# One convolution, two engines: VectorE takes all eight taps of a decoder layer's causal convolution from PSUM, and a query copy moves ahead of the silu steps

## The chip, the cores and the metric

The kernel runs on the 8 NeuronCores of one Trainium2 chip. Each core works on its own input (a batch entry and a half of its tokens and channels) and no core talks to another. The metric is the device time in microseconds of the slowest core of an execution.

## The reference

One decoder layer on x of shape (4, 256, 256) with a context of shape (4, 256, 128), in three blocks, each with a residual and a layer norm:

```
# attention: 16 query heads, 8 key/value heads, head size 128, RMS norm on q and k, masked softmax
q, k, v = x @ Wq.T, x @ Wk.T, x @ Wv.T
q, k = rms_norm(q, q_norm_w), rms_norm(k, k_norm_w)
x = layernorm(x + softmax(mask(q @ k.T * scale)) @ v @ Wo.T)
# a selective state space block on the context, gated by x
xc = in_proj_w @ ctx.T                          # 256 channels x 256 tokens
xc = causal_conv(xc, conv_w, 4 taps) + conv_b   # depthwise: each channel has its own 4 taps
u  = xc * sigmoid(xc)                           # silu
dt_low, Bm, Cm = split(x_proj_w @ u)
dt = softplus(dt_proj_w @ dt_low + dt_b)
state = state * exp(dt * A) + dt * u * Bm       # scanned over the tokens, 16 states a channel
x = layernorm(x + (sum(state * Cm) + D * u) * silu(x))
# feed forward with ternary weights and 8-bit activations
x = layernorm(x + quantized_relu2(x @ tern(c_fc)) @ tern(c_proj))
```

The change touches the line with causal_conv alone, and the order of a copy beside the silu.

## The kernel before

The kernel is written engine by engine: one instruction stream for each of TensorE (pe), VectorE (dve), ScalarE (act), GpSimd (pool) and SyncE (sp, which issues all DMAs). Order within a stream is the order of the code, and streams meet only at semaphores. Channels lie on the 128 partitions, so the 256 channels of the convolution are two halves (i = 0 and 1), each a tile of 128 x 256.

The attention goes in 8 steps s, one key/value head with its two query heads in each. A step on TensorE: `project(s, t)` for two token tiles t into PSUM bank PA; the two halves are copied out by ScalarE and VectorE (`take_qkv`); ScalarE sums squares (`squares`), forms the inverse norms (`inverse_norms`) and, in the first two steps, scales k (`scale_k`; later VectorE's `take_k`); `transpose_qk(s)` turns q and k into PB, from where `take_qT` and `take_kT` copy them; `scores(s)` writes PC; VectorE takes the row maximum, ScalarE the exponentials, GpSimd normalizes, TensorE transposes the probabilities and multiplies by v. The steps are staggered: scores of s stand beside the projection of s + 2. The weights of steps 1 to 4 are split into a high and a low part, so that the projection can be done as three cheaper products: ScalarE and VectorE split step 1 (lines 610 and 796), GpSimd steps 2 to 4 (`split_weights`, lines 444 and 447). The state space block's work is put between these steps by hand.

The order at the start, around the change:

- TensorE: warm-up products; the input projection of the context into PC (line 1248, channels half 1 first); warm-up; `project(0)`, `project(1)`, `transpose_qk(0)`; then it waits until the convolution has been read out of PC; `project(2, 0)`, `scores(0)` into the same PC, `low_rank` (needs u of both halves), `project(2, 1)`, `transpose_qk(1)`.
- ScalarE: the high part of x (line 601); the four tap products of half 1 from PC into `taps`, a view of the probabilities' tile (line 607); the high part of the weights of step 1 (line 610); `take_qkv(0)`; squares, with `silu_magnitude(0)` (the absolute value of conv, line 615) between them; `inverse_norms(0)`; `scale_k(0)`; `take_qkv(1)`; `silu_magnitude(1)`; two exponentials (line 634); `take_qT(0)` (line 519); two logarithms (line 638); the exponential of A_log (line 639); squares of step 1, with the two last exponentials of the silu (line 643) between them.
- VectorE: the low part of x (line 781); the four taps of half 0 from PC (lines 788 and 792, each a multiply and an add into conv); the low part of the weights of step 1 (line 796); `take_qkv(0)`; three sums of the tap products of half 1, from SBUF to SBUF (line 804); `take_qkv(1)` (line 772); `take_kT(0)` (line 819); the silu's exponent (line 876); u (line 882); the row maximum of step 0 (line 835).
- GpSimd: from the time that the weights of step 2 have landed, it splits those of steps 2 and 3 without a pause.

Semaphores: `tap_ready` counts ScalarE's products, `tap_added` the taps of half 0, `half_conv` the sums of half 1; TensorE waits for `tap_ready` and `tap_added` ahead of `project(2, 0)`.

Of the kernel before, what the change touches and what calls it, by code (L numbers as in the profile page):

```python
# [5 lines left out]
B, L, HID = 4, 256, 256  # L6
# [5 lines left out]
DI, NS, RANK, TAPS = 256, 16, 8, 4  # L12
# [3 lines left out]
DC = DI // P  # L16
# [37 lines left out]
def decoder_layer(nc, x, xT, ctxT, params, dt_projT, w_qkvT, w_oT, c_fc, c_projT, out):  # L54
# [8 lines left out]
    ALU = mybir.AluOpType  # L63
    ACT = mybir.ActivationFunctionType
# [3 lines left out]
    with ctx:  # L68
        def sb(name, shape, dt=f32):
            return ctx.enter_context(nc.sbuf_tensor(name, shape, dt))  # L70

        def sem(name):
            return ctx.enter_context(nc.semaphore(name))
# [21 lines left out]
        cw_sb = par_of["conv_w"].rearrange("p (c k) -> p c k", c=DC)  # L95
        cb_sb, dtb_sb, d_sb = par_of["conv_b"], par_of["dt_b"], par_of["d_skip"]
# [16 lines left out]
        conv = sb("conv", [P, DC, L])  # L113
# [30 lines left out]
        probs = sb("probs", [P, 2, LT, REP, L])  # L144
# [1 line left out]

        attnT = sb("attnT", [P, HEADS, L])

        taps = probs[:, 0].rearrange("p t j l -> p (t j) l")


        x1 = sb("x1", [P, LT, HID])

# [38 lines left out]
        PC = ctx.enter_context(nc.psum_tensor("PC", [P, 2, 512], f32))  # L192
# [9 lines left out]
        par_in = sem("par_in")  # L202
# [16 lines left out]
        wqk_ready = sem("wqk_ready")  # L219

        in_done = sem("in_done")
        tap_added = sem("tap_added")
        silu_abs = sem("silu_abs")
        silu_exp = sem("silu_exp")
        silu_ln = sem("silu_ln")
# [31 lines left out]
        w_high = sem("w_high")  # L257
        w_split = sem("w_split")
        first_split = sem("first_split")
        tap_ready = sem("tap_ready")  # L260
        half_conv = sem("half_conv")
        ssq_ready = sem("ssq_ready")
        ln_ready = sem("ln_ready")
        rinv_ready = sem("rinv_ready")
# [103 lines left out]
        def reach(eng, s, value):  # L368

            if value > 0:  # L370
                eng.wait_ge(s, value)
# [113 lines left out]
        def _(act):  # L485
            nc.scalar.preload_act_table_set("natural_log_exp_and_others")

            def take_qkv(s):

                reach(act, pv_done, s - 2)  # L490
                act.wait_ge(proj_done, s * LT + 1)
                nc.scalar.activation(qkv[:, s % 3, 0], PA[:, 0, :], ACT.Copy).then_inc(qkv_ready[0], 1)
# [24 lines left out]
            def take_qT(s):  # L517
                act.wait_ge(qkT_done, s + 1)
                nc.scalar.activation(qT[:, :], PB[:, 0, :], ACT.Copy).then_inc(qT_ready, 1)  # L519
# [80 lines left out]
            act.wait_ge(xT_in, 16)  # L600
            nc.scalar.activation(xT_parts[0][:, :, :], xT_sb[:, :, :], ACT.Copy).then_inc(x_split, 1)

            act.wait_ge(par_in, 16)
            act.wait_ge(in_done, 1)
            for k in range(TAPS):
                bias = cb_sb[:, 1:2] if k == 0 else 0.0
                nc.scalar.activation(taps[:, k], PC[:, 1, k:k + L], ACT.Identity, bias=bias,
                                     scale=cw_sb[:, 1, k:k + 1]).then_inc(tap_ready, 1)
            act.wait_ge(w_in[WHOLE], 16)
            nc.scalar.activation(w_parts[0][:, WHOLE % 2], w_sb[:, WHOLE], ACT.Copy).then_inc(first_split, 1)  # L610
            take_qkv(0)

            def silu_magnitude(i):
                act.wait_ge((tap_added, half_conv)[i], (TAPS, TAPS - 1)[i])
                nc.scalar.activation(sig[:, i], conv[:, i], ACT.Abs).then_inc(silu_abs, 1)

            def scale_k(s):
                act.wait_ge(rinv_ready, s + 1)
                for t in range(LT):
                    r = t * (REP + 1) + REP  # L620
                    k = qkv[:, s, t, REP * HD:(REP + 1) * HD]
                    last = nc.scalar.activation(k, k, ACT.Copy, scale=rinv[:, s, r:r + 1])
                last.then_inc(k_norm_ready, 1)

            squares(0, 0)
            silu_magnitude(0)
            squares(0, 1)
            inverse_norms(0)
            scale_k(0)
            take_qkv(1)  # L630
            silu_magnitude(1)
            for i in range(DC):
                act.wait_ge(silu_abs, i + 1)
                nc.scalar.activation(sig[:, i], sig[:, i], ACT.Exp, scale=-1.0).then_inc(silu_exp, 1)
            take_qT(0)
            for i in range(DC):
                act.wait_ge(silu_exp, i + 1)
                nc.scalar.activation(sig[:, i], sig[:, i], ACT.Ln, bias=1.0).then_inc(silu_ln, 1)
# [93 lines left out]
            for t in range(LT):  # L732
                nc.scalar.activation(gate[:, t], PA[:, t, 0:OWN], ACT.Exp, scale=gate_scale[:, t:t + 1],
                                     bias=gate_bias[:, t:t + 1]).then_inc(gate_exp, 1)
# [11 lines left out]
                                 scale=PART_SCALE).then_inc(part1_ready, 1)  # L746
# [15 lines left out]
        def _(dve):  # L762
# [5 lines left out]
            def take_qkv(s):  # L768
# [12 lines left out]
            nc.vector.tensor_tensor(xT_parts[1][:, :, :], xT_sb[:, :, :], xT_parts[0][:, :, :].bitcast(f32),  # L781
                                    ALU.subtract).then_inc(x_split, 1)

            dve.wait_ge(in_done, DC)
            for k in range(TAPS):
                src = PC[:, 0, k:k + L]
                if k == 0:
                    nc.vector.tensor_scalar(conv[:, 0], src, cw_sb[:, 0, 0:1], cb_sb[:, 0:1], ALU.mult, ALU.add)\
                        .then_inc(tap_added, 1)
                else:  # L790
                    dve.wait_ge(tap_added, k)
                    nc.vector.scalar_tensor_tensor(conv[:, 0], src, cw_sb[:, 0, k:k + 1], conv[:, 0],
                                                   ALU.mult, ALU.add).then_inc(tap_added, 1)

            dve.wait_ge(first_split, 1)
            nc.vector.tensor_tensor(w_parts[1][:, WHOLE % 2], w_sb[:, WHOLE], w_parts[0][:, WHOLE % 2].bitcast(f32),
# [1 line left out]

            take_qkv(0)

            for k in range(1, TAPS):
                dve.wait_ge(tap_ready, k + 1)
                reach(dve, half_conv, k - 1)
                nc.vector.tensor_tensor(conv[:, 1], taps[:, 0] if k == 1 else conv[:, 1], taps[:, k], ALU.add)\
                    .then_inc(half_conv, 1)

            def take_k(s):

# [301 lines left out]
        def _(pe):  # L1110
# [146 lines left out]
            pe.wait_ge(flag_ready, LT)  # L1257
            transpose_qk(0)

            pe.wait_ge(tap_ready, TAPS)  # L1260
            pe.wait_ge(tap_added, TAPS)

            project(2, 0)

# [71 lines left out]
            for h, bank in enumerate((PA[:, 1, :], PB[:, 0, :])):  # L1336
                pe.wait_ge(act_q_ready, h + 1)
                for c in range(FC // 2):
                    k = h * FC // 2 + c
# [83 lines left out]
```

## Time and profile before

| | before |
|---|---|
| median of 2 runs | 125.5 us (125.42 to 125.57) |
| the profiled execution | 125.29 us, its slowest core's span 123.5 us |
| spans of the 8 cores | 122.5 to 123.5 us |
| TensorE busy (share of the span) | 110.6 us (90%) |
| ScalarE busy | 96.1 us (78%) |
| VectorE busy | 92.7 us (75%) |
| GpSimd busy | 39.5 us (32%) |

The span runs from the first to the last instruction of a core; 1.8 us of the profiled execution's time lie around it. Busy time of TensorE includes warm-up products. "Idle before, and who ended it" stands in brackets behind a row of a timeline; times there are microseconds from the span's start. A row with "x3" is a run of three instructions and its time is that of the run.

### The profile page before, as it was taken

What the parts mean: (1) busy time and instruction counts of PE and PEld (TensorE: products, weight loads), DVE (VectorE), ACT (ScalarE), POOL (GpSimd) and SP (SyncE); (2) the same over time, 40 slices, a digit from 0 to 9 for tenths busy, and PEclk for the clock granted to TensorE, in tenths of its full rate; (3) what the DMA queues carried; (4) which work ended last, traced back from release to release, by engine and by line L of the source; (5) the groups of instructions that cost most, each with busy time, mean ns of one, the idle gap of its engine ahead of it and who ended that gap; (6) DMA issues with size and microseconds to landing.
All of it is one profiled execution on the core that took longest, in us unless ns stands there. A gap on an engine that the chain in (4) does not pass through costs nothing. (4 is left out here: it accounts for less than half of the span.)

```text
span 123.5 us, 2081 instructions; the slowest of 8 cores (122.5 to 123.5 us)
## 1 busy us (share of the span) xinstructions
PE 110.6 (90%) x682; PEld 79.6 (64%) x682; DVE 92.7 (75%) x163; ACT 96.1 (78%) x300; POOL 39.5 (32%) x53
## 2 busy tenths in 40 slices
PE   6977987999599999699999998999999999999940
PEld 6874564667468676456557546767868989875820
DVE  0053895854998989998995898297599989976841
ACT  4074859999997989896999979998799579971711
POOL 5200896029452050025037009006400953400000
PEclk9999999999999999999999999999999999999997
DMA  3899284506799699815005004000000000000001
GB/s 106 121 270 349 48 325 170 172 8 145 88 301 240 176 297 332 316 65 165 8 0 170 0 5 170 0 0 0 0 8 0 3 0 0 0 8 0 0 0 42
DMA packets 3835, 12.69 MB, mean 103 GB/s; under 512 B 456, under 2 KB 880, under 8 KB 3696
## 3 DMA queue, kind: packets, MB, share of 16 engines
q1 hardware_dynamic: 3824, 12.55, 35.1%
q8 instruction: 5, 0.08, 0.2%
q14 instruction: 6, 0.05, 0.1%
HBM read 12.40 MB, written 0.16 MB: 102 GB/s over the span
## 5 line engine op out<-in xcount | busy, mean ns | idle before, releaser
L458 POOL TENSOR_SCALAR probs<-probs,rsinv 128x256 f32<-128x256 f32 x24 | 13.0, 560 | 37.9 <-DVE rsinv L955 37.9
L859 DVE TENSOR_TENSOR_SCAN st<-dA,dBu 128x1024 f32<-128x1024 f32 x8 | 19.1, 2392 | 0.6 <-ACT dA L580 0.4
L1163 PE MATMUL PC<-kT,qT 128*128 128x256 f32 x64 | 18.0, 403 | 1.0 <-ACT qT L519 0.9
L565 ACT ACTIVATE probs<-PC,nbias,rinv 128x256 f32<-128x256 f32 x32 | 17.6, 562 | 1.3 <-DVE nbias L830 0.7
L1114 PE MATMUL PD<-warm 128*128 128x128 bf16 x238 | 16.1, 231 | 1.2 <-DVE warm L763 1.0
L1114 PEld LDWEIGHTS PD<-warm 128*128 128x128 bf16 x238 | 15.2, 105 | 2.2 <-DVE warm L763 1.0
L1123 PE MATMUL PA<-w_sb,xT_sb 128*128 128x512 f32 x32 | 15.0, 595 | 1.4 <-DMA w_sb<-in_w_qkvT 1.4
L499 ACT ACTIVATE square<-qkv 128x128 bf16<-128x128 f32 x48 | 14.3, 303 | 2.2 <-DVE qkv L772 2.0
L1222 PE MATMUL PA<-wo_sb,attnT 128*128 128x256 f32 x64 | 15.1, 381 | 0.0
L580 ACT ACTIVATE dA<-dt,A 128x255 f32<-128x255 f32 x32 | 13.7, 506 | 0.8 <-DVE st L859 0.8
L1163 PEld LDWEIGHTS PC<-kT,qT 128*128 128x128 f32 x64 | 10.1, 190 | 6.3 <-issue 1.4
L1222 PEld LDWEIGHTS PA<-wo_sb,attnT 128*128 128x128 f32 x64 | 11.9, 190 | 2.5 <-issue 1.0
L468 POOL TENSOR_TENSOR y_acc<-y_acc,prod 128x512 f32<-128x512 f32 x6 | 9.7, 1613 | 11.3 <-DVE prod L870 11.3
L1203 PE MATMUL PD<-pT,qkv 128*128 128x512 f32 x28 | 13.2, 593 | 0.0
L835 DVE TENSOR_REDUCE PB<-PC 128x4 f32<-128x1024 f32 x7 | 8.6, 1231 | 4.2 <-PE PC L1165 4.2
L1123 PEld LDWEIGHTS PA<-w_sb,xT_sb 128*128 128x128 f32 x32 | 5.8, 190 | 7.2 <-issue 7.2
L1153 PE MATMUL PB<-ident,qkv 128*128 128x128 f32 x48 | 6.7, 276 | 2.9 <-DVE qkv L813 2.6
L499 ACT ACTIVATION_READ_ACCUMULATOR square<-qkv 128x1 f32 x48 | 9.2, 192 | 0.0
L1153 PEld LDWEIGHTS PB<-ident,qkv 128*128 128x128 f32 x48 | 5.3, 142 | 5.6 <-issue 5.5
L341 DVE TENSOR_TENSOR dBu<-du,b_all 128x1024 f32<-128x1024 f32 x7 | 8.5, 1217 | 0.1
L1186 PE MATMUL PD<-ident,probs 128*128 128x128 f32 x60 | 8.0, 275 | 0.6 <-POOL probs L458 0.6
L1186 PEld LDWEIGHTS PD<-ident,probs 128*128 128x128 f32 x60 | 6.6, 140 | 1.9 <-POOL probs L458 1.3
(161 smaller groups left out, 209.8 us busy)
## 6 DMA issues: line engine op xcount, KB each, us to landing
w_sb<-in_w_qkvT SPq DMA_DIRECT2D x8, 512.0 KB, 6.4
b_all<-b_scratch SPq DMA_DIRECT2D x4, 512.0 KB, 10.8
wo_sb<-in_w_oT SPq DMA_DIRECT2D x1, 2048.0 KB, 20.0
c_all<-c_scratch SPq DMA_DIRECT2D x4, 256.0 KB, 11.0
w_sb<-in_c_fc SPq DMA_DIRECT2D x2, 512.0 KB, 12.5
w_sb<-in_c_projT SPq DMA_DIRECT2D x2, 512.0 KB, 3.8
xT_sb<-in_xT SPq DMA_DIRECT2D x1, 256.0 KB, 5.3
x_sb<-in_x SPq DMA_DIRECT2D x1, 256.0 KB, 19.9
```

The costliest lines, as they stand in the source:

```text
L458: last = nc.gpsimd.tensor_scalar(probs[:, s % 2, t, j], probs[:, s % 2, t, j], rsinv[:, s % 2, t * REP + j:t * REP + j + 1], 1.0, ALU.mult ...
L499: last = nc.scalar.activation(square[:, t, j], qkv[:, s % 3, t, j * HD:(j + 1) * HD], ACT.Square, accum_out=ssq[:, s % 2, r:r + 1])
L565: last = nc.scalar.activation(probs[:, s % 2, t, j], PC[:, t, j * L:(j + 1) * L], ACT.Exp, bias=nbias[:, s % 2, k:k + 1], scale=rinv[:, s ...
L580: last = nc.scalar.activation(dA[:, k % 2, n, 1:], dt[:, i, 1:], ACT.Exp, scale=A[:, i, q * SN + n:q * SN + n + 1])
L859: nc.vector.tensor_tensor_scan(st[:, :, :].rearrange("p n l -> p (n l)"), dA[:, k % 2].rearrange("p n l -> p (n l)"), dBu[:, k % 2].rearra ...
L1114: nc.tensor.matmul(PD[:, 1, 0:P], warm[:, :], warm[:, :], start=True, stop=True)
L1123: last = nc.tensor.matmul(PA[:, t, :], xT_sb[:, c, tokens], w_sb[:, s % RING, c], start=(c == 0), stop=(c == HC - 1))
L1153: last = nc.tensor.transpose(dst[:, t * P:(t + 1) * P], qkv[:, s % 3, t, j * HD:(j + 1) * HD], ident[:, :])
L1163: nc.tensor.matmul(PC[:, t, j * L:(j + 1) * L], qT[:, j * L + t * P:j * L + (t + 1) * P], kT[:, :], start=True, stop=False)
L1186: last = nc.tensor.transpose(probsT(s, c)[:, j * L + t * P:j * L + (t + 1) * P], probs[:, s % 2, t, j, c * P:(c + 1) * P], ident[:, :])
L1203: last = nc.tensor.matmul(PD[:, 0, :], qkv[:, s % 3, c, (REP + 1) * HD:], pT[:, c], start=(c == 0), stop=(c == LT - 1))
L1222: last = nc.tensor.matmul(PA[:, t, 0:HID], attnT[:, h, tokens], wo_sb[:, h], start=False, stop=(h == HEADS - 1))
```

## The change

VectorE forms all four taps of both halves straight from PC. Half 1's first two taps stand ahead of the low part of the weights of step 1 (line 796), the other two behind `take_qkv(0)`, where the three sums stood. The four tap products on ScalarE, the three sums on VectorE, the view `taps` and two semaphores go. ScalarE's `take_qT(0)` moves from behind the silu's first exponentials to a place ahead of `silu_magnitude(1)`. TensorE waits for all taps of both halves ahead of `project(2, 0)`.

```diff
-        taps = probs[:, 0].rearrange("p t j l -> p (t j) l")
...
-        tap_added = sem("tap_added")
+        tap_added = [sem(f"tap{i}_added") for i in range(DC)]
...
-            act.wait_ge(par_in, 16)
-            act.wait_ge(in_done, 1)
-            for k in range(TAPS):
-                bias = cb_sb[:, 1:2] if k == 0 else 0.0
-                nc.scalar.activation(taps[:, k], PC[:, 1, k:k + L], ACT.Identity, bias=bias,
-                                     scale=cw_sb[:, 1, k:k + 1]).then_inc(tap_ready, 1)
             act.wait_ge(w_in[WHOLE], 16)
             nc.scalar.activation(w_parts[0][:, WHOLE % 2], w_sb[:, WHOLE], ACT.Copy).then_inc(first_split, 1)
             take_qkv(0)
 
             def silu_magnitude(i):
-                act.wait_ge((tap_added, half_conv)[i], (TAPS, TAPS - 1)[i])
+                act.wait_ge(tap_added[i], TAPS)
                 nc.scalar.activation(sig[:, i], conv[:, i], ACT.Abs).then_inc(silu_abs, 1)
...
             take_qkv(1)
+            take_qT(0)
             silu_magnitude(1)
             for i in range(DC):
                 act.wait_ge(silu_abs, i + 1)
                 nc.scalar.activation(sig[:, i], sig[:, i], ACT.Exp, scale=-1.0).then_inc(silu_exp, 1)
-            take_qT(0)
...
+            def add_tap(i, k):
+
+                src = PC[:, i, k:k + L]
+                if k == 0:
+                    nc.vector.tensor_scalar(conv[:, i], src, cw_sb[:, i, 0:1], cb_sb[:, i:i + 1], ALU.mult, ALU.add)\
+                        .then_inc(tap_added[i], 1)
+                else:
+                    dve.wait_ge(tap_added[i], k)
+                    nc.vector.scalar_tensor_tensor(conv[:, i], src, cw_sb[:, i, k:k + 1], conv[:, i],
+                                                   ALU.mult, ALU.add).then_inc(tap_added[i], 1)
+
             dve.wait_ge(in_done, DC)
             for k in range(TAPS):
...
+                add_tap(0, k)
+            for k in range(TAPS // 2):
+                add_tap(1, k)
 
             dve.wait_ge(first_split, 1)
...
             take_qkv(0)
 
-            for k in range(1, TAPS):
-                dve.wait_ge(tap_ready, k + 1)
-                reach(dve, half_conv, k - 1)
-                nc.vector.tensor_tensor(conv[:, 1], taps[:, 0] if k == 1 else conv[:, 1], taps[:, k], ALU.add)\
-                    .then_inc(half_conv, 1)
+            for k in range(TAPS // 2, TAPS):
+                add_tap(1, k)
...
-            pe.wait_ge(tap_ready, TAPS)
-            pe.wait_ge(tap_added, TAPS)
+            for i in range(DC):
+                pe.wait_ge(tap_added[i], TAPS)
 
             project(2, 0)
```

## Rows read from the trace of the kernel before

**Rows 1.** Spans and mean granted TensorE clock of two of the eight cores.
```profile
core 4: 123.5 us, clock 0.993
core 7: 122.5 us, clock 0.988
```

**Rows 2.** Timeline of TensorE on core 4: start, duration, engine, line, operation.
```profile
16.83 0.85 PE L1153 MATMUL PB<-ident,qkv 128*128 128x128 f32 x6 [0.33 <-ACT qkv L622]
17.44 0.48 PE L1131 MATMUL PA<-w_high,xT_high 128*128 128x512 f32 x1
...
19.95 0.70 PE L1163 MATMUL PC<-kT,qT 128*128 128x256 f32 x2 [0.87 <-ACT qT L519]
...
22.32 1.06 PE L1231 MATMUL PD<-u,par 128*40 128x256 f32 x4
```

**Rows 3.** Timeline of TensorE on core 7, the first scores.
```profile
18.95 0.70 PE L1163 MATMUL PC<-kT,qT 128*128 128x256 f32 x2 [0.88 <-ACT qT L519]
```

**Rows 4.** Timeline of ScalarE on core 4.
```profile
7.53 1.64 ACT L607 ACTIVATE probs<-PC,par 128x256 f32<-128x256 f32 x4
11.07 1.06 ACT L610 ACTIVATE w_high<-w_sb 128x1024 fp32r<-128x1024 f32 x1 [1.91 <-DMA w_sb<-in_w_qkvT]
...
16.60 0.58 ACT L492 ACTIVATE qkv<-PA 128x512 f32<-128x512 f32 x1
18.38 0.42 ACT L615 ACTIVATE sig<-conv 128x256 f32<-128x256 f32 x1 [1.21 <-DVE conv L804]
...
19.32 0.57 ACT L519 ACTIVATE qT<-PB 128x512 f32<-128x512 f32 x1
19.80 0.71 ACT L638 ACTIVATE sig<-sig 128x256 f32<-128x256 f32 x2
...
21.41 0.71 ACT L643 ACTIVATE sig<-sig 128x256 f32<-128x256 f32 x2
```

**Rows 5.** Timeline of VectorE on core 4.
```profile
8.26 0.54 DVE L788 TENSOR_SCALAR conv<-PC,par 128x256 f32<-128x256 f32 x1
8.84 1.52 DVE L792 SCALAR_TENSOR_TENSOR conv<-PC,par,conv 128x256 f32<-128x256 f32 x3
12.16 1.23 DVE L796 TENSOR_TENSOR w_low<-w_sb,w_high 128x1024 fp32r<-128x1024 f32 x1 [1.80 <-ACT w_high L610]
...
14.22 0.42 DVE L804 TENSOR_TENSOR conv<-probs 128x256 f32<-128x256 f32 x1
14.75 3.60 DVE L804 TENSOR_TENSOR conv<-conv,probs 128x256 f32<-128x256 f32 x2
18.27 0.68 DVE L772 COPY qkv<-PA 128x512 f32<-128x512 f32 x1
18.87 0.47 DVE L819 TENSOR_SCALAR kT<-PB,wqk 128x256 f32<-128x256 f32 x1
20.23 0.97 DVE L876 SCALAR_TENSOR_TENSOR sig<-conv,sig 128x256 f32<-128x256 f32 x2 [0.89 <-ACT sig L638]
21.84 0.76 DVE L882 TENSOR_TENSOR u<-conv,sig 128x256 f32<-128x256 f32 x2 [0.64 <-ACT sig L643]
...
22.60 1.23 DVE L835 TENSOR_REDUCE PB<-PC 128x4 f32<-128x1024 f32 x1
```

**Rows 6.** Timeline of GpSimd on core 4.
```profile
14.38 2.51 POOL L447 TENSOR_TENSOR w_low<-w_sb,w_high 128x1024 fp32r<-128x1024 f32 x1
16.86 1.21 POOL L444 TENSOR_SCALAR w_high<-w_sb 128x1024 fp32r<-128x1024 f32 x1
18.16 2.42 POOL L447 TENSOR_TENSOR w_low<-w_sb,w_high 128x1024 fp32r<-128x1024 f32 x1
```

**Rows 7.** Timeline of VectorE on core 2, the low part of step 1's weights.
```profile
11.36 1.23 DVE L796 TENSOR_TENSOR w_low<-w_sb,w_high 128x1024 fp32r<-128x1024 f32 x1 [0.62 <-ACT w_high L610]
```

**Rows 8.** The page's costliest groups: the scans (busy, mean ns, idle before).
```profile
L859 DVE TENSOR_TENSOR_SCAN st<-dA,dBu 128x1024 f32<-128x1024 f32 x8 | 19.1, 2392 | 0.6 <-ACT dA L580 0.4
```

**Rows 9.** Timelines of VectorE and GpSimd on core 4 near the last scan.
```profile
100.02 3.12 DVE L859 TENSOR_TENSOR_SCAN st<-dA,dBu 128x1024 f32<-128x1024 f32 x1 [0.37 <-ACT dA L580]
...
99.73 1.26 POOL L468 TENSOR_TENSOR y_acc<-y_acc,prod 128x512 f32<-128x512 f32 x1 [0.63 <-DVE prod L870]
```

More of the change, by code:

```diff
@@ L259, in decoder_layer @@
         first_split = sem("first_split")
-        tap_ready = sem("tap_ready")
-        half_conv = sem("half_conv")
         ssq_ready = sem("ssq_ready")
@@ L782, in _ @@
                                     ALU.subtract).then_inc(x_split, 1)
+            def add_tap(i, k):
[7 more added lines that the diff above has]
+                                                   ALU.mult, ALU.add).then_inc(tap_added[i], 1)
             dve.wait_ge(in_done, DC)
             for k in range(TAPS):
[L786 to L793, printed above, removed]
+                add_tap(0, k)
+            for k in range(TAPS // 2):
+                add_tap(1, k)
             dve.wait_ge(first_split, 1)
```

## The prediction, made before the changed kernel was run

> **What bounds the kernel now.** I read the views from the outside in: the cores first, then TensorE's timeline for its idle times, then the timelines of the engines that ended them.
>
> The cores: the slowest, core 4, has a span of 123.5 us, and core 7, the fastest, 122.5 us [rows 1]. Set beside them when the first scores start: 19.95 us on core 4, 18.95 on core 7 [rows 2, 3]. The difference is 103.55 us on both. So whatever happens behind the first scores takes the same time on an early and on a late core, and the 1.0 us between cores is made before them. A shift of the start passes through to the end, as long as the order and spacing of what follows stay.
>
> What sets that start? TensorE ends `project(2, 0)` at 19.95 - 0.87 = 19.08 and idles 0.87 us until qT is there [rows 2]. ScalarE copies qT only at 19.32, although the transposes it reads end at 16.83 + 0.85 = 17.68 [rows 2, 4]. Ahead of the copy stand `silu_magnitude(1)`, which idles 1.21 us for the convolution of half 1, and two exponentials [rows 4]. The convolution is late on VectorE: of three equal sums from SBUF to SBUF the first took 0.42 us, the two others 3.60 together, to 18.35 [rows 5]. In just that time GpSimd runs its splitting, 14.38 to 16.89, 16.86 to 18.07, and from 18.16 on [rows 6]. These sums also hold up `take_qkv(1)` of VectorE (18.27) and `take_kT(0)` (18.87 to 19.34) [rows 5]. Copies that read PSUM in the same stretch, at 18.27 and 18.87, took 0.68 and 0.47 us beside GpSimd's work of 18.16 to 20.58 [rows 5, 6], in line with the 0.51 us of a 128x256 tap from PSUM that runs while GpSimd is idle (1.52 / 3). That is the reading: a VectorE instruction with both inputs in SBUF stands still while GpSimd's instruction runs, one that reads PSUM doesn't.
>
> The Trainium skill, "SBUF — State Buffer", section "SBUF: two separate sides", states the lock as a rule: the pair of ports that VectorE and GpSimd share goes to one of them for a whole instruction, and VectorE needs it for two SBUF inputs or in a two-port mode. By that rule, the trace agrees, with 3.60 us for two sums.
>
> **The change, part by part.** ScalarE's four tap products, 1.64 us from 7.53, go [rows 4]. They are worth nothing: behind them ScalarE idles 1.91 us for a DMA, until 11.07, and that DMA stays [rows 4].
>
> Half 1's first two taps go ahead of line 796. Their price is in the rows, as half 0 does the same: 8.84 - 8.26 = 0.58 from the first tap to the second, and 1.52 / 3 = 0.51 for each later one, so 1.09 us [rows 5]. On core 4 VectorE idles 1.80 us there, waiting for the high part [rows 5], so they are hidden: 0. Without cover they would delay the low part of the weights by up to 1.09 us, and with it `project(1)`. On core 2 the cover is 0.62 us [rows 7], so that core loses 0.47 us of what it gains; its first scores come before core 4's, so it doesn't become the slowest.
>
> The other two taps stand behind `take_qkv(0)`, from 14.22. Their price beside a running GpSimd is not in the trace: half 0's ran while GpSimd was idle. They read PSUM and conv in SBUF, so only one input is in SBUF. From below: 2 x 0.51 = 1.02 us, done at 15.25 [rows 5]. From above: held as the sums were, done at 18.35. I take the lower bound, as the nearest rows, the PSUM copies of 0.68 and 0.47 beside GpSimd, ran undisturbed [rows 5]. The removed sums took 4.13 us in all (14.22 to 18.35), so VectorE is free 3.1 us earlier.
>
> TensorE's new wait, for half 1's taps ahead of `project(2, 0)`, has the projection, the scores and all else queued behind it. It is met at 15.25, and TensorE comes to it at 17.44 [rows 2]: 0. Even at 17.2 it would cost nothing.
>
> `take_qkv(1)` on VectorE then waits for the projection alone and starts near 16.6, as ScalarE's does (16.60) [rows 4]; it takes 0.68, so it is done by 17.3. `take_kT(0)` follows the transposes: 17.7 to 18.2. qT: ScalarE leaves `take_qkv(1)` at 17.18, waits 0.5 us for the transposes and copies from 17.72 to 18.29. The move makes this wait possible, but before, ScalarE idled 1.21 us in the same place, so it costs nothing. Both copies are there before 19.08, and the scores can follow the projection at once: TensorE gains 0.87 us here.
>
> The rest of the head gains less, as ScalarE has no more slack. From qT's start to the next instruction it needs 19.80 - 19.32 = 0.48, from the absolute value to the end of the two exponentials 19.32 - 18.38 = 0.94 [rows 4]. So the logarithms start at 17.72 + 0.48 + 0.94 = 19.14 instead of 19.80: 0.66 earlier. VectorE's exponent step (line 876) has two SBUF inputs. It comes at 20.23 - 0.66 = 19.57 and meets GpSimd's second low part. That part starts a little sooner than before, since no sum holds GpSimd any more, and ends near 20.3 (20.58 before) [rows 6]. Before, line 876 came at 20.23 and both were done at 21.20 [rows 5], 0.62 behind GpSimd's end. After: 20.3 + 0.62 = 20.9 to 21.0. ScalarE reaches its last silu exponentials at 21.41 - 0.66 = 20.75, the second of them half of 0.71 later, at 21.1, so the hold is hidden by at least 0.1 us. u is complete at 22.60 - 0.66 = 21.94 and the row maximum starts there; the scores end at 22.32 - 0.87 = 21.45, before it [rows 2, 5]. `low_rank` needs u as well. So everything behind it moves by 0.66 us, and 0.2 us of TensorE's 0.87 turns into a new wait for u.
>
> The change issues no DMA and moves past none; the stores and loads of the state space block follow xdbl and come 0.66 us earlier with it. GpSimd's queue behind the two splits waits for VectorE's inverse sums and shifts alike.
>
> The sum: 0 (products) + 0 (two early taps) + 0 (TensorE's wait) - 0.66 = -0.66 us on core 4. Against the profiled execution 125.29 - 0.66 = 124.63; the median of the runs shown is 0.2 us higher, so 125.5 - 0.66 = 124.8 us.
>
> **The rivals.**
>
> *The late taps are held by GpSimd* although they read PSUM. For: conv is read from and written to SBUF, and no tap ran beside GpSimd before. Against: the PSUM copies, which also write SBUF. The taps end at 18.35; TensorE's wait, met at 17.44 before, now costs 0.91, the scores start at 19.95 as before and row maximum follows at 22.33 in place of 22.60. The gain is 0.27 us: 125.2.
>
> *Slower: the early taps have no cover.* Place: VectorE ahead of line 796. Price: up to 1.09 us, straight into `project(1)`, since on core 4 the low part is done at 13.39 and the projection follows within 0.2 us. It decides the sign when the cover falls below 1.09 - 0.66 = 0.43 us on the core that is last. Core 4 has 1.80, core 2 0.62 [rows 5, 7], so the margin is thin on one core and wide on the slowest; with no cover at all the time is 125.5 + 1.09 - 0.66 = 125.9. It hangs on when one DMA lands.
>
> *More than forecast: a later meeting of the two engines falls the other way.* The last scan took 3.12 us against (19.1 - 3.12) / 7 = 2.28 for the others, since GpSimd began its addition at 99.73, ahead of it [rows 8, 9]. If the new spacing (0.2 us more on TensorE than behind it) puts VectorE first there, another 0.84 us go: 124.0. Against: both sides hang on the same shift, as the equal 103.55 us show.
>
> *The change does nothing*: something fixed in time, a weight DMA, takes the shift back: 125.5. Against: 103.55 us on an early and a late core.
>
> **How the numbers follow.** The chances: the forecast (124.5 to 125.1) 66 in 100; taps held, 125.2, 11; nothing, 125.5, 9; a later meeting won, 124.0, 6; no cover, 125.9, 8. The range 124.1 to 125.7 leaves out the last two for the most part. A measurement of this kernel can tell about 2%, or 2.5 us, from no change; none of the cases reaches that, so within 2% gets 0.97, faster 0.02, slower 0.01 for what I haven't seen.
>
> **What would show it.** On the slowest core: taps of half 1 at 0.5 us each from 14.2 on, while GpSimd runs; qT from 17.7; no idle time ahead of the scores at 19.1; line 876 longer than before, over 1.2 us; a small idle time ahead of `low_rank`; span minus start of the scores up from 103.55 to 103.75. The forecast is wrong if the taps take over 1 us each, if line 796 starts over 0.4 us later on the slowest core, or if the 103.75 doesn't hold.

## The result: 0.65% faster, 0.8 us of 125.6, and where it came from

The changed kernel takes 124.72 us in the median, the kernel before beside it 125.57. The ratio is 0.9935, 95% interval 0.9908 to 0.9963, so it is 0.5 to 1.2 us faster, and within the 2% that was set as "same". Forecast were 124.8 us and 0.66 us.

| | before | after |
|---|---|---|
| the profiled execution's slowest span | 123.5 us | 123.0 us |
| spans of the 8 cores | 122.5 to 123.5 | 122.0 to 123.0 |
| TensorE busy | 110.6 | 109.6 |
| ScalarE busy | 96.1 | 95.1 |
| VectorE busy | 92.7 | 91.3 |

The cores, and then the head of core 4 in the four timelines that the prediction rests on; they answer to [rows 1, 2, 4 to 6]. The line numbers of the changed kernel are a few lower: scores 1156 (before 1163), the silu's exponent 869 (876), u 875 (882), GpSimd's high and low part 440 and 443 (444, 447).

```profile
core 4: 122.8 us, clock 0.998
core 5: 123.0 us, clock 0.994
core 7: 123.0 us, clock 0.989
```

TensorE on core 4:

```profile
16.37 0.85 PE L1146 MATMUL PB<-ident,qkv 128*128 128x128 f32 x6
16.98 0.47 PE L1124 MATMUL PA<-w_high,xT_high 128*128 128x512 f32 x1
...
18.45 0.59 PE L1156 MATMUL PC<-kT,qT 128*128 128x256 f32 x2
...
21.35 1.06 PE L1224 MATMUL PD<-u,par 128*40 128x256 f32 x4 [0.63 <-DVE u L875]
```

ScalarE on core 4:

```profile
17.25 0.60 ACT L515 ACTIVATE qT<-PB 128x512 f32<-128x512 f32 x1 [0.54 <-PE PB L1146]
...
18.67 0.71 ACT L628 ACTIVATE sig<-sig 128x256 f32<-128x256 f32 x2
...
20.42 0.75 ACT L633 ACTIVATE sig<-sig 128x256 f32<-128x256 f32 x2
```

VectorE on core 4:

```profile
8.88 1.52 DVE L782 SCALAR_TENSOR_TENSOR conv<-PC,par,conv 128x256 f32<-128x256 f32 x3
10.32 0.54 DVE L778 TENSOR_SCALAR conv<-PC,par 128x256 f32<-128x256 f32 x1
10.89 0.48 DVE L782 SCALAR_TENSOR_TENSOR conv<-PC,par,conv 128x256 f32<-128x256 f32 x1
12.02 1.23 DVE L792 TENSOR_TENSOR w_low<-w_sb,w_high 128x1024 fp32r<-128x1024 f32 x1 [0.64 <-ACT w_high L600]
...
13.76 0.99 DVE L782 SCALAR_TENSOR_TENSOR conv<-PC,par,conv 128x256 f32<-128x256 f32 x2
16.39 0.69 DVE L762 COPY qkv<-PA 128x512 f32<-128x512 f32 x1 [1.64 <-PE PA L1124]
17.26 0.48 DVE L812 TENSOR_SCALAR kT<-PB,wqk 128x256 f32<-128x256 f32 x1 [0.18 <-PE PB L1146]
19.11 1.62 DVE L869 SCALAR_TENSOR_TENSOR sig<-conv,sig 128x256 f32<-128x256 f32 x2 [1.36 <-ACT sig L628]
20.87 0.76 DVE L875 TENSOR_TENSOR u<-conv,sig 128x256 f32<-128x256 f32 x2
...
21.64 1.23 DVE L828 TENSOR_REDUCE PB<-PC 128x4 f32<-128x1024 f32 x1
```

GpSimd on core 4:

```profile
14.23 2.40 POOL L443 TENSOR_TENSOR w_low<-w_sb,w_high 128x1024 fp32r<-128x1024 f32 x1
16.59 1.06 POOL L440 TENSOR_SCALAR w_high<-w_sb 128x1024 fp32r<-128x1024 f32 x1
17.73 2.37 POOL L443 TENSOR_TENSOR w_low<-w_sb,w_high 128x1024 fp32r<-128x1024 f32 x1
```

What to see. The two late taps take 0.99 us, from 13.76 to 14.75, while GpSimd is at work; the second lies inside its low part of 2.40 us from 14.23. On core 1 both lie inside one low part and take 0.99 us as well (VectorE, then GpSimd):

```profile
13.40 0.99 DVE L782 SCALAR_TENSOR_TENSOR conv<-PC,par,conv 128x256 f32<-128x256 f32 x2
```
```profile
13.38 2.39 POOL L443 TENSOR_TENSOR w_low<-w_sb,w_high 128x1024 fp32r<-128x1024 f32 x1
```

The sums in their place took 0.42 and 3.60 [rows 5]. VectorE now idles 1.64 us for the projection instead of being late for it. kT is copied at 17.26, right behind the transposes. The scores have no idle time ahead of them. And a new wait has come up: TensorE idles 0.63 us ahead of `low_rank`, for u. A part of it is the silu's exponent step, which takes 1.62 us where it took 0.97: it starts at 19.11, while GpSimd works on until 17.73 + 2.37 = 20.10. The larger part is something else, as two experiments below show.

A core's start moves with its DMAs by 1 us and more (the first transposes start between 15.68 and 16.83 us before, between 15.33 and 16.81 after), so single cores of two profiles are badly compared by span. Two differences are free of that, and all the experiments are read by them: from the first transposes (line 1146, before 1153) to the row maximum (line 828, before 835), the *head*; and from the first transposes to the end of the span, the *rest*. Core 4 before: 22.60 - 16.83 = 5.77 and 123.5 - 16.83 = 106.67 us [rows 1, 2, 5]. Core 4 after: 21.64 - 16.37 = 5.27 and 122.8 - 16.37 = 106.43. From the row maximum to the end it is 100.9 us before and 101.0 after in the median of the cores: next to nothing of the gain is lost or won there.

On core 4 alone the head gains 0.50 us and the rest only 0.24. The missing 0.26 us lie behind the last computation. VectorE's last instruction on core 4, before and after:

```profile
120.97 0.41 DVE L1036 TENSOR_SCALAR x<-x3p,mv,rstd 128x256 f32<-128x256 f32 x1 [0.60 <-ACT rstd L721]
```
```profile
120.01 0.41 DVE L1029 TENSOR_SCALAR x<-x3p,mv,rstd 128x256 f32<-128x256 f32 x1 [0.60 <-ACT rstd L711]
```

It stands 120.97 - 22.60 = 98.37 us behind the row maximum before, and 120.01 - 21.64 = 98.37 after. What is left behind it, the store of the result and the end, took 2.53 us before and 2.79 after. So differences of 0.2 to 0.3 us in the rest of a single core can be the end's own. Measured from the first transposes to this instruction, the change gains 0.65 us in the median of the eight cores (104.31 to 103.66) and 0.50 on core 4.

In many executions of the experiments one or both halves of the chip showed spans of about 130 us and more at a granted clock of 0.82 to 0.89, so every core count and median span from here on is of the cores with a granted clock above 0.95. Median over them, in us:

| kernel | cores | head | rest | rest, lowest to highest |
|---|---|---|---|---|
| before | 8 | 5.96 | 106.85 | 106.66 to 107.62 |
| changed | 8 | 5.25 | 106.22 | 106.03 to 107.67 |
| taps only | 8 | 5.20 | 106.12 | 105.77 to 106.37 |
| move only | 6 | 5.55 | 106.41 | 106.21 to 106.65 |
| late taps from SBUF | 6 | 5.41 | 106.33 | 106.23 to 106.53 |
| no early taps | 6 | 5.25 | 106.13 | 106.00 to 106.22 |
| all taps early | 4 | 5.20 | 106.10 | 106.02 to 106.16 |
| logarithms in PSUM | 6 | 5.11 | 106.03 | 105.96 to 106.07 |
| GpSimd waits | 8 | 5.11 | 106.00 | 105.96 to 106.07 |
| logarithms in PSUM, no move | 4 | 4.45 | 105.69 | 105.51 to 106.01 |
| logarithms in PSUM, early split | 8 | 5.10 | 105.41 | 105.33 to 105.55 |
| the three together | 4 | 4.45 | 104.85 | 104.80 to 104.94 |
| the three, no early taps | 4 | 4.46 | 104.90 | 104.87 to 105.02 |

By this measure the change is worth 106.85 - 106.22 = 0.63 us behind the transposes. What it costs or gains ahead of them, the measure doesn't see.

The table's first row also shows what set the head before. From the end of the held sums to the row maximum it is 22.60 - 18.35 = 4.25 us on core 4 [rows 5], and 4.25 to 4.28 on all eight cores, while the heads spread from 5.77 to 6.64: on every core the row maximum followed the end of the convolution.

### The profile page after: what moved, and what is told of

It is laid out like the page before. It is cut to its first block and busy times, and to the rows that moved or that the text cites. A ratio compares the mean times of both kernels' runs of the same rounds, so it can differ in the third digit from the quotient of the medians.

```text
span 123.0 us, 2075 instructions; the slowest of 8 cores (122.0 to 123.0 us)
## 1 busy us (share of the span) xinstructions
PE 109.6 (89%) x682; PEld 79.2 (64%) x682; DVE 91.3 (74%) x164; ACT 95.1 (77%) x296; POOL 39.1 (32%) x53
## 5 line engine op out<-in xcount | busy, mean ns | idle before, releaser
L1124 PE MATMUL PA<-w_high,xT_high 128*128 128x512 f32 x16 | 7.5, 471 | 0.6 <-DVE w_low L792 0.6
```

## The experiments

### Which of the two edits gives the gain: taps only, move only

```diff
             take_qkv(1)
-            take_qT(0)
             silu_magnitude(1)
             for i in range(DC):
                 act.wait_ge(silu_abs, i + 1)
                 nc.scalar.activation(sig[:, i], sig[:, i], ACT.Exp, scale=-1.0).then_inc(silu_exp, 1)
+            take_qT(0)
```

> The taps of the change alone: VectorE takes all eight from PSUM, take_qT(0) stays behind the silu's first exponentials. Theory A (the late convolution was the whole cause, and the move of qT is not needed): qT then starts at about 18.1 us and is there before the projection of step 2 ends, so the scores still follow it at once; the silu's steps come 0.5 us earlier but then stand longer before GpSimd's second low part. Time as the changed kernel's, 0.8 us below before. Rival (the move carries part of the gain): between, 0.3 us below before. In the trace theory A wants no idle time ahead of the scores.

Measured: a rest of 106.12 us, 0.1 below the changed kernel. ScalarE and TensorE on its core 3:

```profile
17.58 0.71 ACT L624 ACTIVATE sig<-sig 128x256 f32<-128x256 f32 x2
18.19 0.58 ACT L515 ACTIVATE qT<-PB 128x512 f32<-128x512 f32 x1
```
```profile
19.11 0.59 PE L1156 MATMUL PC<-kT,qT 128*128 128x256 f32 x2
...
21.62 1.06 PE L1224 MATMUL PD<-u,par 128*40 128x256 f32 x4 [0.23 <-DVE u L875]
```

qT is there at 18.77, the scores start at 19.11 and with no idle time. Theory A holds in the time: the taps bring the whole gain, the move none. The exponent step starts sooner without the move and is held longer, 1.88 to 2.44 us.

The move alone, applied to the kernel before:

```diff
             take_qkv(1)
+            take_qT(0)
             silu_magnitude(1)
...
-            take_qT(0)
```

> The move of qT alone: ScalarE's tap products and VectorE's three sums stay as before. Theory (scores need kT as well, and kT still stands behind the held sums): qT starts at 17.7 on a core that is timed as the profiled one before, kT still at 18.9, so the scores start about 0.5 us earlier instead of 0.87; the silu gains 0.45. Time 0.4 us below before, half of the change. Rival (qT was the only thing late): 0.8 us below before. Rival (nothing): equal to before. The two sums should take about 3.6 us as before.

Measured: 106.41, so 0.44 us below before, as the theory has it. On core 0 TensorE waits for kT now, which stands behind the held sums (VectorE, then TensorE):

```profile
13.91 3.60 DVE L804 TENSOR_TENSOR conv<-conv,probs 128x256 f32<-128x256 f32 x2
17.44 0.68 DVE L772 COPY qkv<-PA 128x512 f32<-128x512 f32 x1
18.04 0.47 DVE L819 TENSOR_SCALAR kT<-PB,wqk 128x256 f32<-128x256 f32 x1
```
```profile
18.65 0.67 PE L1163 MATMUL PC<-kT,qT 128*128 128x256 f32 x2 [0.42 <-DVE kT L819]
```

0.73 for the taps alone and 0.44 for the move alone don't add to 0.63: both remove the same wait.

### Is it GpSimd that holds a VectorE instruction with two inputs in SBUF?

The changed kernel, with a copy of half 1's projection in SBUF (ScalarE, 259 columns), from which the last two taps read. Operation, size and place are the same. (TensorE also waits for the copy ahead of `project(2, 0)`; the copy is made long before.)

```diff
+            act.wait_ge(in_done, 1)
+            nc.scalar.activation(pc_copy, PC[:, 1, 0:PAD + L], ACT.Copy).then_inc(pc_copied, 1)
...
                 src = PC[:, i, k:k + L]
+                if i == 1:
+                    dve.wait_ge(pc_copied, 1)
+                if i == 1 and k >= TAPS // 2:
+                    src = pc_copy[:, k:k + L]
```

> The changed kernel, but the last two taps of half 1 read a copy of the projection in SBUF that ScalarE makes at 7.5 us, so that both inputs lie in SBUF; same operation, same size. Theory (GpSimd holds a VectorE instruction with two SBUF inputs, and not one that reads PSUM): these two taps take 2.5 to 3.7 us together in place of 0.99, the kernel loses half or all of its gain, 0 to 0.4 us below before. Rival (the sums were slow for another reason, say that they waited for ScalarE's products): 0.9 us for the two, and the time of the changed kernel.

VectorE and GpSimd on its core 3:

```profile
14.05 3.00 DVE L791 SCALAR_TENSOR_TENSOR conv<-probs,par,conv 128x256 f32<-128x256 f32 x2
```
```profile
14.22 2.56 POOL L446 TENSOR_TENSOR w_low<-w_sb,w_high 128x1024 fp32r<-128x1024 f32 x1
16.74 1.22 POOL L443 TENSOR_SCALAR w_high<-w_sb 128x1024 fp32r<-128x1024 f32 x1
```

Two taps of 0.99 us become 3.00 to 3.37 us on the six cores, by nothing but the memory of one input. They end at 17.05, about when GpSimd's instruction has ended (14.22 + 2.56 = 16.78). That shows the hold. In time it costs only 0.1 us (106.33 against 106.22), less than expected. The taps now end 0.38 to 0.75 us behind the start of the first transposes, where TensorE's wait for them ahead of `project(2, 0)` comes due. The projection starts 0.69 to 0.97 us behind the transposes' start, in place of 0.6 on seven cores of the changed kernel; the profile names no releaser for so short a wait, but the taps are what the edit made late. On core 1, whose transposes start at 15.67:

```profile
16.62 0.47 PE L1133 MATMUL PA<-w_high,xT_high 128*128 128x512 f32 x1
```

The scores come up to 0.36 us later, but the row maximum waits for u and not for them, so most of it is hidden. In the kernel before, two sums were held one behind the other, and the second ended at 18.35 [rows 5], 1.52 us behind the start of the transposes; that is what cost the time.

From the other side, the silu's exponent step, which the change left held. First its second input is put into PSUM:

```diff
-                nc.scalar.activation(sig[:, i], sig[:, i], ACT.Ln, bias=1.0).then_inc(silu_ln, 1)
+                nc.scalar.activation(PD[:, 1 - i, L:2 * L], sig[:, i], ACT.Ln, bias=1.0).then_inc(silu_ln, 1)
...
-                    nc.vector.scalar_tensor_tensor(sig[:, i], conv[:, i], 0.0, sig[:, i], ALU.min, ALU.subtract)
+                    nc.vector.scalar_tensor_tensor(sig[:, i], conv[:, i], 0.0, PD[:, 1 - i, L:2 * L], ALU.min, ALU.subtract)
```

> The changed kernel, but ScalarE writes the silu's two logarithms to free parts of PD, so that VectorE's exponent step (line 869) has one input in PSUM and one in SBUF. Theory (behind the scores the head is now set by this step, which GpSimd's second low part holds for 1.15 to 2.81 us in place of 0.97, most on the cores where the weights of step 2 land late): the step takes under 1.0 us on every core, row maximum comes 0.1 to 0.6 us earlier after the transposes, and the time is 0.2 to 0.4 us below the changed kernel. Rival (ScalarE's own queue hides the hold): equal to the changed kernel.

And then GpSimd is made to start that low part only behind u, with the step untouched:

```diff
                 pool.wait_ge(w_high, g - WHOLE)
+                if g == WHOLE + 2:
+                    pool.wait_ge(u_ready, DC)
```

> The changed kernel, but GpSimd starts the second low part (weights of step 3) only when both halves of u are ready. It is needed at 28 us and done by 24. Same theory as for the logarithms in PSUM, from the other engine: the exponent step takes under 1.0 us, time 0.2 to 0.4 us below the changed kernel. If both kernels agree, the hold is shown from either side. Rival: equal to the changed kernel, or slower if the later low part meets something else on VectorE.

The step and GpSimd's low part in the first (core 1), and in the second (core 2):

```profile
18.88 0.75 DVE L869 SCALAR_TENSOR_TENSOR sig<-conv,PD 128x256 f32<-128x256 f32 x2 [1.34 <-ACT PD L628]
...
17.52 2.37 POOL L443 TENSOR_TENSOR w_low<-w_sb,w_high 128x1024 fp32r<-128x1024 f32 x1
```
```profile
18.93 0.76 DVE L871 SCALAR_TENSOR_TENSOR sig<-conv,sig 128x256 f32<-128x256 f32 x2 [1.37 <-ACT sig L630]
...
21.45 2.38 POOL L445 TENSOR_TENSOR w_low<-w_sb,w_high 128x1024 fp32r<-128x1024 f32 x1 [3.96 <-DVE u L877]
```

0.75 and 0.76 us on every core, in place of 1.15 to 2.81, a head of 5.10 to 5.14 us everywhere, and a rest of 106.03 and 106.00, 0.2 us below the changed kernel. Two edits on two engines agree. In the second both inputs lie in SBUF, so it is not the two inputs by themselves that make the step slow.

The wait ahead of `low_rank` doesn't go with the hold. TensorE on core 1 of the first:

```profile
20.99 1.06 PE L1224 MATMUL PD<-u,par 128*40 128x256 f32 x4 [0.46 <-DVE u L875]
```

It is 0.46 or 0.47 us on five of six cores there and on seven of eight with GpSimd waiting, against 0.46 to 0.82 in the changed kernel. On core 4 of the changed kernel, then, 0.46 of the 0.63 us have another cause; the last experiments find it in the move of qT. What the hold costs depends on when the weights of step 2 land, as GpSimd starts by them. On core 5 of the changed kernel they landed so late that it cost most (VectorE, then TensorE):

```profile
18.07 2.81 DVE L869 SCALAR_TENSOR_TENSOR sig<-conv,sig 128x256 f32<-128x256 f32 x2 [1.37 <-ACT sig L628]
```
```profile
16.94 0.47 PE L1124 MATMUL PA<-w_high,xT_high 128*128 128x512 f32 x1 [0.77 <-POOL w_low L443]
...
21.50 1.06 PE L1224 MATMUL PD<-u,par 128*40 128x256 f32 x4 [0.82 <-DVE u L875]
```

The step ends 18.07 + 2.81 = 20.88, 0.62 us behind the end of GpSimd's low part, and on core 4 it ends 0.63 behind it. Core 5's head is 6.46 us, the longest of the eight, and 0.18 below what core 5 had before.

### What the early taps cost

```diff
             for k in range(TAPS):
                 add_tap(0, k)
-            for k in range(TAPS // 2):
-                add_tap(1, k)
...
-            for k in range(TAPS // 2, TAPS):
+            for k in range(TAPS):
                 add_tap(1, k)
```

> The changed kernel with all four taps of half 1 behind take_qkv(0), none ahead of the low part of the weights of step 1. The convolution is then done 1.1 us later, at about 15.8, still ahead of every reader. Theory (the early taps cost something only on cores where the high part is ready within 1.1 us of half 0's last tap, and these are seldom the last): equal to the changed kernel within 0.2 us. Rival (the early taps delay project(1) on the core that sets the time): up to 0.5 us below the changed kernel, 1.3 below before.

Measured: a rest of 106.13 against 106.22. An early tap costs time ahead of the transposes, though, where the rest doesn't look, so the spans decide: over all its timed executions the median span is 122.8 us, the same as that of the taps-only kernel measured beside it, which has the two early taps, and 0.6 below the kernel before (123.4). Two early taps cost nothing that can be told. Core by core the cover is thin: in the changed kernel VectorE has 0.19 to 0.70 us of idle time left ahead of the low part on seven cores, and on core 5 the profile shows none. Then their number was doubled, all four ahead:

```diff
-            for k in range(TAPS // 2):
+            for k in range(TAPS):
                 add_tap(1, k)
...
-            for k in range(TAPS // 2, TAPS):
-                add_tap(1, k)
```

> The changed kernel with all four taps of half 1 ahead of the low part of the weights of step 1: 2.05 to 2.1 us there in place of 1.1. This doubles the suspected cost of the early taps. Theory (they cost what their 2.1 us stand out beyond the idle time of 0.6 to 1.8 us that VectorE had there): project(1) starts 0.5 to 1.0 us later on most cores and the time rises by 0.4 to 0.9 us over the changed kernel, to about that of before. Rival (there is slack behind it): equal to the changed kernel.

The ratio to the kernel before is 1.0018, with a wide interval of 0.9941 to 1.0095. The median span over the timed executions says more: 123.0, against 123.2 for the kernel before and 122.2 for the one with the logarithms in PSUM, both measured beside it. So of the gain some 0.2 us are left. The rest behind the transposes is unharmed (106.10); the loss lies ahead of them. VectorE and TensorE on core 6:

```profile
11.01 1.52 DVE L782 SCALAR_TENSOR_TENSOR conv<-PC,par,conv 128x256 f32<-128x256 f32 x3
12.47 1.22 DVE L792 TENSOR_TENSOR w_low<-w_sb,w_high 128x1024 fp32r<-128x1024 f32 x1
```
```profile
13.85 0.47 PE L1122 MATMUL PA<-w_high,xT_high 128*128 128x512 f32 x1 [1.28 <-DVE w_low L792]
```

No idle time is left ahead of the low part, on any core, and `project(1)` waits for it, 1.28 us here. The rival of the prediction in which the early taps have no cover is real, then: its cost shows in the time somewhere between two and four taps.

### Beyond the change

GpSimd has a second place like it. At about 31.8 us TensorE idles 1.3 us, in the kernel before as in the changed one, for VectorE's scaling of k (two 128x128), which takes about 1.65 us beside the low part of step 4. VectorE, GpSimd and TensorE on core 4 of the kernel before:

```profile
30.87 1.67 DVE L813 TENSOR_SCALAR qkv<-qkv,rinv 128x128 f32<-128x128 f32 x2 [0.20 <-ACT rinv L509]
```
```profile
29.89 2.37 POOL L447 TENSOR_TENSOR w_low<-w_sb,w_high 128x1024 fp32r<-128x1024 f32 x1
```
```profile
32.79 0.85 PE L1153 MATMUL PB<-ident,qkv 128*128 128x128 f32 x6 [1.27 <-DVE qkv L813]
```

The logarithms in PSUM, and in addition:

```diff
             for s in range(STEPS - 2):
...
-                normalize(s)
                 if s + 4 in SPLIT:
                     split_weights(s + 4)
+                normalize(s)
```

> The logarithms in PSUM, and GpSimd splits the weights of step 4 ahead of the normalization of step 0 in place of behind it. At 31.8 us TensorE idles 1.3 us because VectorE's scaling of k stands while GpSimd forms that low part; moved ahead it runs from about 24 to 27.5, where VectorE reads PSUM. The normalization then ends about 1.5 us later, at 29.4, near to when TensorE wants it. Theory: 0.5 to 1.3 us below the kernel with the logarithms in PSUM alone. Rival (the late normalization takes the place of the wait): equal to it or slower.

Ratio to before 0.9874, 0.9817 to 0.9930, against 0.9935 for the change (0.9908 to 0.9963, so the two intervals still touch; the rest, lowest to highest, doesn't). GpSimd, VectorE and TensorE on core 5:

```profile
25.10 2.36 POOL L443 TENSOR_TENSOR w_low<-w_sb,w_high 128x1024 fp32r<-128x1024 f32 x1
27.43 1.85 POOL L454 TENSOR_SCALAR probs<-probs,rsinv 128x256 f32<-128x256 f32 x4
```
```profile
29.73 0.48 DVE L806 TENSOR_SCALAR qkv<-qkv,rinv 128x128 f32<-128x128 f32 x2 [0.25 <-ACT rinv L505]
```
```profile
29.34 1.09 PE L1179 MATMUL PD<-ident,probs 128*128 128x128 f32 x8
30.47 0.84 PE L1146 MATMUL PB<-ident,qkv 128*128 128x128 f32 x6
```

The scaling of k takes 0.48 us and the idle time is gone. The rest falls by 0.62 us to 105.41, not by the whole 1.3: the normalization ends at 29.28, and the transposes of the probabilities start at 29.34, as the rival said in part.

With nothing held any more, is the move of qT still neutral? The logarithms in PSUM, and `take_qT(0)` put back behind the first exponentials, as in the first diff of the experiments:

> The kernel with the logarithms in PSUM, but take_qT(0) back behind the silu's first exponentials, as in the kernel before. With nothing held by GpSimd the move of qT ahead of the silu should now cost: the silu's chain starts at once behind take_qkv(1) instead of 1.1 us later, and qT, copied at about 1.6 us after take_qkv(1), is there when the projection ends. Theory: from the first transposes to the row maximum 4.5 to 4.7 us instead of 5.10, the idle time ahead of low_rank gone, 0.4 to 0.6 us below the kernel with the logarithms in PSUM alone. Rival (qT now late, scores wait for it): 5.0 or more.

The head is 4.45 us on three of four cores (5.02 on the fourth), against 5.10. So the move costs 0.65 us of the head once the hold is gone; in the changed kernel GpSimd's hold hides that. The idle time ahead of `low_rank` is gone too, on all cores: it was the move's. Of these 0.65, only 0.34 arrive at the end (105.69 against 106.03), a little less than expected. The scaling of k then meets GpSimd for 1.76 to 1.80 us in place of 1.65, which is 0.1 us of the loss; the rest of it wasn't traced. The timed ratio, 0.9839 with 0.9566 to 1.0111, decides nothing. Both edits together:

> All that the runs point to: eight taps on VectorE from PSUM, logarithms in PSUM, take_qT(0) not moved, GpSimd's split of the weights of step 4 ahead of the normalization of step 0. If the parts add: from the first transposes to the end 104.8 to 105.0 us, against 105.4 with the move and 106.2 for the changed kernel; 1.2 to 1.4 us below the changed kernel, 2.0 below before. Rival (a shorter head is taken back at the next wait): as with the move.

104.80 to 104.94 us on the four cores, as the sum had it. TensorE on core 1, whose span is 120.1 us:

```profile
17.30 0.59 PE L1156 MATMUL PC<-kT,qT 128*128 128x256 f32 x2
...
19.51 1.06 PE L1224 MATMUL PD<-u,par 128*40 128x256 f32 x4
```

No idle time ahead of the scores or of `low_rank`. The rest is 106.85 - 104.85 = 2.0 us below the kernel before and 1.4 below the changed one; the gain beyond the change is twice the change's own. The median span over its timed executions was 121.4, against 123.4 for the kernel before. Without the early taps besides:

> The last kernel with all four taps of half 1 behind take_qkv(0), so that nothing stands ahead of the low part of the weights of step 1. Theory: behind the first transposes the same 104.8 to 104.95 us, and the cores where VectorE had no idle time there start project(1) up to 0.5 us sooner; 0 to 0.2 us below the last kernel, 1.9 to 2.1 us below before. Rival (the taps now end too late for the silu): over 105.0 us behind the transposes.

104.90, and a median span of 121.45 against 123.5: no different, though `project(1)` had been expected to start sooner on some cores. The changed kernel itself, run beside these:

> The changed kernel itself, beside the two others on the same chip, as the measure for them: 0.6 to 0.8 us below before.

had no core in its profile that the table could use. Over its timed executions the median span of 18 cores is 122.8 us: 0.6 below the kernel before (123.4), as expected, and 1.4 above the three together (121.4), which agrees with the rests. Neither of the two last versions has a timed ratio, so their 2.0 us rest on the profiled cores and the median spans.

## Why the prediction held, and which steps did not

**What set the start of the scores: right.** Held sums delay the convolution, `take_qkv(1)` and kT; the convolution delays qT. All three are shown, the hold by changing the memory of one input, and the split between qT and kT by the move alone, where kT becomes the last. The constant 4.25 us from the convolution to the row maximum says the same.

**The price of the late taps: right, the lower bound.** 0.99 us beside GpSimd, forecast 1.02. Had the rival of held taps been true it would have cost less than was priced: the two held taps of the experiment took 3.0 to 3.4 us and moved the rest by 0.1 us, where the prediction gave 0.4. The pricing assumed that both taps are held as the sums were, to 18.35; in the experiment the first tap got in ahead of GpSimd and only the second was held, by one instruction.

**The early taps and the removed products: right as far as tested.** The early taps don't show in the time. On core 4 of the changed kernel 0.64 us of idle time is left ahead of the low part; core 2, for which a loss was forecast, has 0.26, and it is core 5 that has none. That the four products on ScalarE were worth nothing is argued from its wait for the DMA, 1.91 us [rows 4]; no run takes them away alone.

**ScalarE's chain: right.** From qT to the logarithms 18.67 - 17.25 = 1.42 us, forecast 0.48 + 0.94.

**The size of TensorE's gain at the scores: wrong.** "TensorE gains 0.87 us here." From transposes to scores it is 19.95 - 16.83 = 3.12 us before [rows 2] and 18.45 - 16.37 = 2.08 after, a gain of 1.04. The idle time in the row is counted from the modelled end of a matmul that takes 0.4 us, while the next of the kind starts 0.23 us after it. The sum of the forecast doesn't use this term, but a check does: "span minus start of the scores up from 103.55 to 103.75". It is 104.35 us on core 4 and 103.94 to 104.60 on all. By the prediction's own words, "the forecast is wrong [...] if the 103.75 doesn't hold". The 0.60 us beyond it on core 4 are, but for rounding, 0.17 from this term, 0.16 by which the head gained too little, and 0.26 behind the last computation. The row maximum, not the scores, was the anchor to use: from it to the end it is 100.9 to 101.0 before and 100.9 to 101.2 after.

**The exponent step's hold: right in kind, too small.** That the step would end 0.62 us behind GpSimd's low part was right, 0.62 and 0.63 on two cores. "The hold is hidden by at least 0.1 us" was not, on most cores. Removing it takes the head from 5.25 to 5.11 us in the median, and on core 5 it alone made ScalarE idle 1.23 us. The prediction moved GpSimd's work with the rest of the core. But the weights of step 2 landed when they did before (GpSimd started at 12.84 and 12.82 on core 4) while the transposes came 0.46 us sooner, so the low part ended 20.10 - 16.37 = 3.73 us behind them and not the 20.3 - 16.83 = 3.47 of the forecast. It costs about 0.2 us of what the change could have given.

**The move: right number, wrong reason.** It was put at nothing, as before "ScalarE idled 1.21 us in the same place". But that idle time was the convolution's, and the change removes it. With the exponent step free, the move costs 0.65 us of the head; it costs nothing in the changed kernel only because GpSimd would hold the step anyway. That was luck.

**The total**: 0.66 forecast, 0.63 behind the transposes, 0.82 timed (0.5 to 1.2). The sum was worked out for core 4, and there the head gained 0.50 us: the hold, put at nothing, took 0.16. The median of the cores comes out near 0.66 because other cores had more to gain than the two that the prediction had read: cores 4 and 7 had the shortest heads before, 5.77 us, against 5.96 in the median, as their sums ended soonest behind the transposes. So the agreement of the total is in part luck. Everything behind the row maximum up to the last computation shifted as one block, as was said from two cores' equal difference (98.37 us on core 4 both times), and the last scan's meeting with GpSimd fell as before.

The Trainium skill's page "SBUF — State Buffer", section "SBUF: two separate sides", names two kinds of VectorE instruction that need the shared ports: those with two SBUF inputs, and those in a two-port mode, which `tensor_scalar` can enter by its part "Who interferes with whom". By that rule, the trace agrees for the first kind, with 0.99 to 3.00 us for the taps. The scaling of k, a `tensor_scalar` from SBUF to SBUF, fits the second (0.48 to 1.65 us); that it ran in such a mode, no row shows.

## What to carry to other kernels

When an instruction takes a multiple of its twins' time, look at what GpSimd runs in those microseconds. Here the gains came from moving one operand to PSUM, or GpSimd's work to a stretch where VectorE reads PSUM, and not from taking work off an engine that waits anyway. A wait in front of a moved step is free only as long as the other thing that was late there stays late: price a move again for the kernel that the rest of the change makes. Compare kernels from a fixed event inside each core to the end, since the start moves with the DMAs by more than such a change is worth.

## What the runs showed of the hardware

- One input moved from PSUM to SBUF tripled the time of two otherwise equal VectorE instructions beside GpSimd: 0.99 to 3.00 us for two of 128x256. With GpSimd idle, the exponent step took the same with both inputs in SBUF as with one in PSUM: 0.76 and 0.75 us for two of 128x256.
- GpSimd loses a little too: its high part of 128x1024 took 1.21 us beside the held sums [rows 6], 1.22 beside the taps read from SBUF, and 1.06 in the changed kernel.
- The idle time that the profile gave behind a matmul was too short by what the next could have overlapped: here 0.17 us (0.87 shown, 1.04 gained).
